# A decoder on one core: routing sums moved to TensorE, causal masks issued ahead, and GpSimd's part subtractions tied to VectorE's normalised outputs

## The chip, the cores and the metric

The kernel runs on one core of a Trainium2 chip. A core has five engines that each execute their own instruction stream and meet through semaphores only: TensorE (PE, matrix products into PSUM), VectorE (DVE), ScalarE (ACT), GpSimd (POOL) and SyncE (SP, which here issues DMA transfers). The metric is the device time of one execution in microseconds, as the median of several runs; lower is better.

## The reference, cut to what matters

The reference is a decoder in f32 on `x` of 16 batches x 128 tokens x 128 features, with a layer norm after each block:

```python
x = layernorm(x + self_attention(x))              # 16 heads of 8, keys and values from a latent of 32
x = layernorm(x + rope_causal_attention(x, ctx))  # 16 heads of 8
x = layernorm(x + routed_ffn(x))                  # only the best 15 of 128 tokens of a batch
x = layernorm(x + wide_attention(x))              # 16 heads of 64
x = layernorm(x + masked_attention(x, ctx))       # 16 heads of 8, key mask multiplies the scores
x = layernorm(x + recurrence(x))                  # gates, a scan over the 16 batches
```

The router gives each token the weight `x @ router_w + router_b`; the largest weights of a batch are chosen, and the chosen tokens go through a small block with attention among themselves and an MLP.

## The kernel before

The blocks follow each other. `small_head_attention` (L273) runs twice: as layer 0 with 32 units (16 batches of self-attention, `self0`, then 16 of the roped causal cross-attention, `cross0`), where it also routes the second stage's outputs, and as layer 1 with 16 units (`cross1` with a key mask), where it also runs the recurrence. Between them stand `routed_ffn` (L874) and `wide_head_attention` (L1243).

Inside `small_head_attention` every engine has a function `slot(t)` and executes it for t = -8, -7, ... in the order written; one slot advances a software pipeline by one unit (a batch). Unit t has its scores in slot t, its shifted scores in slot t+1, its values in t+2, its normalised outputs in t+3, its output projection in t+4, its layer norm in t+5.

The 16 heads have only 8 features each, so queries and keys are split into three bf16 parts, high, middle and low, which are stacked with their products' partners in the rows of one operand, six terms in all. For each pair of units: ACT writes `high` (L605), POOL subtracts it (`rest`, L845), ACT writes `middle` from it (L652), POOL subtracts that (`low`, L851), and SP copies six terms into the stacked operand by DMA (`stack`, L369: one transfer for `high`, three that need `middle`, two that need `low`). In the kernel before `rest` of a pair b, b+1 is made in slot b-4, and `middle`, `low` and their transfers belong to slot b-3. For units with a key mask POOL also multiplies the keys by it (L837, odd slots, ahead of the subtraction in the same slot).

The scores of a unit are computed twice. PE writes them for the row maxima, in two halves g of 8 heads (L409); DVE reduces each half (L696), and splits the 16 maxima of a token into three bf16 parts with four small instructions (L705, L707, L709, L711, all reading and writing SBUF). PE transposes these parts (`mT`, L566), ACT copies them (L668), and PE then writes the transposed scores minus the maxima (L422, L427), which ACT turns into exponentials (L584). In causal stages PE first writes the masks into the banks (L398), two products for each half of each kind of scores; they stand just ahead of the half's scores. DVE normalises a unit's outputs in the slot's first half (L728, semaphore `on_ready`); the second half of the maxima and the split follow.

Routing in layer 0: POOL multiplies the normalised x by the router's row (L820), DVE sums the products over the features (L754) and adds the router's bias (L756); a slot later PE spreads the weights over the partitions (L496), DVE compares each with each (L763, L765), sums the comparisons (L771) and makes a one-hot selection (L773); PE multiplies x and the attention mask with it (L501).

In `routed_ffn` each instruction's wait is a named semaphore; the values' weighted sum over 15 slots is one DVE reduce over a transposed view (L1072, `vsum`). In `wide_head_attention` a slot covers one unit of two halves of 8 heads; PE's slot contains, in this order, a second k projection, values of an earlier unit, the two V projections (L1360, L1366) and the first half's scores (L1294). DVE's maximum (L1446) and subtraction into `P` (L1449) follow those.

Of the kernel before, what the change touches and what calls it, by code (L numbers as in the profile page):

```python
# [6 lines left out]
ALU = mybir.AluOpType  # L7
# [64 lines left out]
def one(t, i):  # L72
# [42 lines left out]
        ("c_rw_row", "L0_ffn_router_w_row", D), ("c_rb", "L0_ffn_router_b", 1), ("r_bo", "L1_ffn_bo", D)]  # L115
# [157 lines left out]
def small_head_attention(nc, name, banks, sb, X, stages, own_outputs=None, later_loads=None, late_loaded=None):  # L273
# [8 lines left out]

    N = B * len(stages)
# [6 lines left out]
    others_ps, chosen_ps = banks[:, 7, 2 * S:3 * S], xr_ps[:, 0:2 * TOP].rearrange("p (n c) -> p n c", n=2)  # L290
# [36 lines left out]
    with ExitStack() as ctx:  # L327
# [6 lines left out]
        if any("key_mask" in w for w in stages):  # L334
# [12 lines left out]
            sem("rstd_ready"), sem("x_new"))  # L347
        if steps:
            xr_done, xr_ready, gates_done, gates_ready, terms, c_ready = (
                sem(n) for n in ("xr_done", "xr_ready", "gates_done", "gates_ready", "terms", "c_ready"))  # L350
        if routes:
            weighed, weight_step, others_done, compared, rank_step, chosen_done, chosen_ready, scaled = (
                sem(n) for n in ("weighed", "weight_step", "others_done", "compared", "rank_step", "chosen_done",
                                 "chosen_ready", "scaled"))
# [6 lines left out]
        def routed(b):  # L361
            return routes and N - B <= b < N

        @block.sync
        def _(sp):
# [7 lines left out]
            def slot(t):  # L373
                b = t + 4
# [18 lines left out]
        def _(pe):  # L393
# [100 lines left out]
            def others_spread(z):  # L494
                pe.wait_ge(weight_step, 2 * z + 2)
                nc.tensor.transpose(others_ps, sb["wt"][:, z:z + 1].to_broadcast([S, S]), sb["ident"][:])\  # L496
                    .then_inc(others_done, 1)

            def chosen(z):
                pe.wait_ge(rank_step, 2 * z + 2)  # L500
                nc.tensor.matmul(chosen_ps[:, 0, :], X[:, z, :], sb["sel"][:, z, :], start=True, stop=True)  # L501
                nc.tensor.matmul(chosen_ps[:, 1, :], sb["amask"][:, min(z, MB - 1), :], sb["sel"][:, z, :],
                                 start=True, stop=True).then_inc(chosen_done, 1)

            def slot(t):
# [4 lines left out]
                for g in range(2):  # L510
                    if has(t):
                        causal_mask(t, g, S_ps, "causal", max_ready)
                    if has(i):
# [12 lines left out]
                    if routed(t - 7):  # L526
                        pe.wait_ge(compared, 2 * (t - 7 - (N - B)) + 2)
# [6 lines left out]
                    if routed(zg):  # L534
# [1274 lines left out]
```

## Time and profile before

| | us |
|---|---|
| median of 3 runs | 747.28 |
| lowest and highest | 746.85 to 749.71 |
| the profiled execution | 750.55 |
| its span, first to last instruction | 748.5 |

The profiled execution had a mean granted TensorE clock of 0.912. In its span of 748.5 us PE was busy 574.2 us (77%), DVE 514.9 (69%), ACT 384.6 (51%) and POOL 300.7 (40%). In the rows below times are us from the start of the span unless they are marked ns, and L12 is line 12 of the kernel before. `banks` is PSUM, `PEld` the weight load of TensorE, `SPq` the issue of a DMA by SyncE. A bracket behind an instruction holds the idle time of its engine just ahead of it and the instruction that ended it.

### The profile page before, as it was taken

How to read it: one execution, taken by the hardware profiler on the slowest of the kernel's cores; microseconds unless marked ns; L12 is line 12 of the kernel's file. 1: busy time of each engine (PE TensorE's matmuls, PEld its weight loads, DVE VectorE, ACT ScalarE, POOL GpSimd, SP SyncE). 2: the span in 40 equal slices, each digit the busy share in tenths (PEclk: the TensorE clock that was granted, in tenths of full speed). 3: DMA queues.
4: the chain of work that ended last, by engine and by line, in shares of the span. 5: the costliest groups of instructions: out<-in, count | busy, mean ns of one | idle time of the engine just before them, and what ended most of it. 6: DMA issues, size and time to landing. Idle time of an engine off the chain costs nothing. (4 is left out here: it accounts for less than half of the span.)

```text
span 748.5 us, 18854 instructions
## 1 busy us (share of the span) xinstructions
PE 574.2 (77%) x7190; PEld 458.8 (61%) x7190; DVE 514.9 (69%) x1179; ACT 384.6 (51%) x789; POOL 300.7 (40%) x512
## 2 busy tenths in 40 slices
PE   1578789998988573537999999999996578778860
PEld 1356677666655462326887787787785356667750
DVE  5468887677887569466577777767764467777637
ACT  1467666555544200125666667657653356656633
POOL 1324566454533330022345454454545424443425
PEclk9889999999999687578999999999999579999995
DMA  4455553222110000000000000000000323121001
GB/s 132 113 156 171 143 150 87 61 64 51 44 37 4 0 1 0 0 11 4 8 6 4 7 4 4 7 4 4 2 2 1 84 51 79 44 51 38 3 0 57
DMA packets 43514, 31.55 MB, mean 42 GB/s; under 512 B 2992, under 2 KB 41648, under 8 KB 42800
## 3 DMA queue, kind: packets, MB, share of 16 engines
q1 hardware_dynamic: 43008, 30.25, 15.3%
q8 instruction: 49, 0.80, 0.4%
q10 hardware_dynamic: 432, 0.29, 0.2%
q14 instruction: 25, 0.20, 0.1%
HBM read 9.56 MB, written 1.05 MB: 14 GB/s over the span
## 5 line engine op out<-in xcount | busy, mean ns | idle before, releaser
L696 DVE TENSOR_REDUCE mx<-banks 128x8 f32<-128x1024 f32 x96 | 117.4, 1223 | 76.3 <-PE banks L409 76.3
L1509 POOL TENSOR_TENSOR P<-P,rinv 128x1024 f32<-128x1024 f32 x32 | 60.7, 1898 | 96.4 <-DVE rinv L1458 96.4
L1321 PE MATMUL banks<-xT,loaded_last 128*128 128x128 f32 x512 | 70.4, 291 | 0.4 <-ACT xT L1433 0.4
L1321 PEld LDWEIGHTS banks<-xT,loaded_last 128*128 128x128 f32 x512 | 65.0, 204 | 2.5 <-ACT xT L1433 0.7
L584 ACT ACTIVATE PT<-banks 128x1024 f32<-128x1024 f32 x48 | 49.3, 1027 | 31.7 <-PE banks L427 31.6
L584 ACT ACTIVATE P<-banks 128x1024 f32<-128x1024 f32 x48 | 49.3, 1027 | 27.1 <-PE banks L427 27.1
L1390 ACT ACTIVATE PT<-banks 128x1024 f32<-128x1024 f32 x32 | 32.8, 1025 | 56.8 <-PE banks L1302 56.8
L1398 ACT ACTIVATE QW<-banks,d_qbs,d_qs 128x128 f32<-128x128 f32 x128 | 48.1, 460 | 19.4 <-PE banks L1321 19.4
L427 PE MATMUL banks<-big,minus 64*128 64x128 bf16 x768 | 56.1, 223 | 0.0
L845 POOL TENSOR_TENSOR big<-big 128x512 f32<-128x512 f32 x24 | 27.8, 1157 | 69.6 <-ACT big L605 69.2
L1454 DVE TENSOR_REDUCE rsum<-P 128x8 f32<-128x1024 f32 x32 | 39.0, 1220 | 22.2 <-ACT P L1385 22.2
L802 POOL TENSOR_TENSOR ve<-mv,eps 128x1 f32<-128x1 f32 x48 | 10.8, 224 | 101.1 <-DVE mv L739 101.1
L566 PE MATMUL banks<-identb,mxb 128*128 128x128 bf16 x48 | 10.6, 222 | 49.3 <-DVE mxb L711 49.3
L1294 PEld LDWEIGHTS banks<-KW,QW 64*128 64x128 f32 x512 | 31.4, 187 | 27.0 <-issue 23.1
L1294 PE MATMUL banks<-KW,QW 64*128 64x128 f32 x512 | 37.2, 284 | 12.0 <-DVE P L1449 12.0
L1446 DVE TENSOR_REDUCE mx<-banks 128x8 f32<-128x1024 f32 x32 | 39.1, 1222 | 9.3 <-PE banks L1294 9.3
L1449 DVE TENSOR_TENSOR P<-banks,mx 128x1024 f32<-128x1024 f32 x32 | 39.2, 1224 | 4.4 <-PE banks L1302 2.2
L566 PEld LDWEIGHTS banks<-identb,mxb 128*128 128x128 bf16 x48 | 4.6, 97 | 60.2 <-issue 49.8
L422 PE MATMUL banks<-KW 64*128 64x128 bf16 x544 | 40.3, 225 | 0.3
L427 PEld LDWEIGHTS banks<-big,minus 64*128 64x128 bf16 x768 | 38.9, 98 | 0.0
L1385 ACT ACTIVATE P<-P 128x1024 f32<-128x1024 f32 x32 | 34.1, 1066 | 8.5 <-DVE P L1449 8.5
L851 POOL TENSOR_TENSOR big<-big 128x512 bf16<-128x512 f32 x24 | 27.8, 1157 | 23.8 <-ACT big L652 23.8
(310 smaller groups left out, 1614.4 us busy)
## 6 DMA issues: line engine op xcount, KB each, us to landing
KW<-big SPq DMA_DIRECT2D x102, 128.0 KB, 2.6
VW<-big SPq DMA_DIRECT2D x42, 128.0 KB, 2.6
loaded_last<-in_last_dram SPq DMA_DIRECT2D x2, 768.0 KB, 5.1
loaded_late<-in_late_dram SPq DMA_DIRECT2D x1, 1026.0 KB, 5.6
loaded_late<-in_late_dram SPq DMA_DIRECT2D x1, 1025.5 KB, 5.5
ctx<-in_ctxT_dram SPq DMA_DIRECT2D x1, 1024.0 KB, 5.1
QW<-in_repeat_dram SPq DMA_DIRECT2D x1, 1024.0 KB, 5.1
kmask<-in_mask_BxS_ik_dram SPq DMA_DIRECT2D x1, 1024.0 KB, 5.3
```

Source lines behind the costliest of these rows:

```text
L422: nc.tensor.matmul(T_ps[:, j, e * S:(e + 1) * S], st[rows, 4 * g + e, 1, cols], st[rows, 4 * g + e, 0, cols], start=not causal, stop=False ...
L427: last = nc.tensor.matmul(T_ps[:, j, e * S:(e + 1) * S], sb["minus"][rows, 4 * g + e, :], sb["mT"][rows, b % 2, :], start=False, stop=True ...
L584: nc.scalar.activation(probs[b % 2][:, u, :, :].rearrange("p h q -> p (h q)"), T_ps.rearrange("p a c -> p (a c)"), ACT.Exp).then_inc(exp_r ...
L696: nc.vector.tensor_reduce(sb["mx16"][:, :, 4 * g:4 * g + 4], S_ps.rearrange("p j (e k) -> p j e k", k=S), op=ALU.max, axis=AX.X).then_inc( ...
L1294: last = nc.tensor.matmul(S_ps[:, e, a * S:(a + 1) * S], sb["QW"][rows, p, HP * u + a, :], keys[rows, p, HP * u + a, :], start=True, stop= ...
L1321: last = nc.tensor.matmul(bank[:, e * S:(e + 1) * S], weight[:, pair * 128:(pair + 1) * 128], sb["xT"][:, q, :], start=True, stop=True)
L1385: nc.scalar.activation(sb["P"][:, u, :, :], sb["P"][:, u, :, :], ACT.Exp).then_inc(exp_ready, 1)
L1398: last = nc.scalar.activation(sb["QW"][:, q, pair, :], (bank_a, bank_b)[c][:, e * S:(e + 1) * S], ACT.Identity, bias=sb["d_qbs"][:, pair:p ...
L1446: nc.vector.tensor_reduce(sb["mx"][:], unit, op=ALU.max, axis=AX.X).then_inc(max_ready, 1)
L1449: nc.vector.tensor_tensor(sb["P"][:, u, :, :], unit, bc(sb["mx"][:], 2, S), ALU.subtract)\
L1454: nc.vector.tensor_reduce(sb["rsum"][:, u, :], sb["P"][:, u, :, :], op=ALU.add, axis=AX.X)\
L1509: nc.gpsimd.tensor_tensor(sb["P"][:, u, :, :], sb["P"][:, u, :, :], bc(sb["rinv"][:, u, :], 2, S), ALU.mult).then_inc(p_ready, 1)
```

## The change

Six edits, of which most are in `small_head_attention`:

- Routing: the product with the router's row, the sum over the features and the sum of the comparisons are taken from GpSimd and VectorE. PE transposes the normalised x, ACT copies it (`xr`), and PE multiplies it with the router's column; the comparisons are written as bf16 with the roles of the two tokens exchanged, and PE multiplies them with a column of ones. VectorE adds the bias and copies the counts. The chain is one slot longer. PE's product with the attention mask moves to the FFN's start, where ScalarE copies its result.
- Masks: the products of the first half (g = 0) are issued at the end of the slot before, ahead of the mT transpose.
- Subtractions: `rest` moves from slot b-4 to b-3 and `low` from b-3 to b-2, and both wait until VectorE has normalised the slot's outputs. ScalarE's `middle` goes to the end of its slot, SP's two transfers of `low` to the start of slot b-2.
- FFN: the reduce of the values becomes four VectorE additions and one of GpSimd.
- Wide attention: the first half's scores are issued ahead of the two V projections.
- Setup: a column of ones and an inverted causal mask are made ahead of VectorE's memsets of the stacks.

```diff
+                b = t + 2
+                if has(b) and t % 2 == 0:
+                    sp.wait_ge(low_ready, b // 2 + 1)
+                    stack(b, range(4, 6))
                 b = t + 4
                 if has(b) and t % 2 == 0:
                     sp.wait_ge(rows_zeroed, 3)
@@ -381,8 +393,6 @@
                 if has(b) and t % 2:
                     sp.wait_ge(middle_ready, b // 2 + 1)
                     stack(b, range(1, 4))
-                    sp.wait_ge(low_ready, b // 2 + 1)
-                    stack(b, range(4, 6))
...
-            def others_spread(z):
-                pe.wait_ge(weight_step, 2 * z + 2)
-                nc.tensor.transpose(others_ps, sb["wt"][:, z:z + 1].to_broadcast([S, S]), sb["ident"][:])\
-                    .then_inc(others_done, 1)
+            def ranking(t):
+                z = t - 6 - (N - B)
+                if 0 <= z < B:
+                    pe.wait_ge(xr_ready, z + 1)
+                    nc.tensor.matmul(weight_ps, sb["xr"][:], sb["c_rw"][:], start=True, stop=True).then_inc(rank_products, 1)
+                if 0 <= z - 1 < B:
+                    pe.wait_ge(weight_ready, z)
+                    nc.tensor.transpose(others_ps, sb["wt"][:, z - 1:z].to_broadcast([S, S]), sb["ident"][:])\
+                        .then_inc(rank_products, 1)
+                if 0 <= z - 2 < B:
+                    pe.wait_ge(compared, 2 * z)
+                    for k in range(2):
+                        last = nc.tensor.matmul(counts_ps[:, k:k + 1], sb["compared"][:, k, :], sb["oneb"][:],
+                                                start=True, stop=True)
+                    last.then_inc(rank_products, 1)
 
             def chosen(z):
                 pe.wait_ge(rank_step, 2 * z + 2)
-                nc.tensor.matmul(chosen_ps[:, 0, :], X[:, z, :], sb["sel"][:, z, :], start=True, stop=True)
-                nc.tensor.matmul(chosen_ps[:, 1, :], sb["amask"][:, min(z, MB - 1), :], sb["sel"][:, z, :],
-                                 start=True, stop=True).then_inc(chosen_done, 1)
...
                 for g in range(2):
-                    if has(t):
+                    if has(t) and g:
                         causal_mask(t, g, S_ps, "causal", max_ready)
-                    if has(i):
+                    if has(i) and g:
                         causal_mask(i, g, T_ps, "causal_t", exp_ready)
...
                     if routed(t - 7):
-                        pe.wait_ge(compared, 2 * (t - 7 - (N - B)) + 2)
+                        pe.wait_ge(weight_ready, t - 7 - (N - B) + 1)
+                    if routed(t - 8):
+                        pe.wait_ge(compared, 2 * (t - 8 - (N - B)) + 4)
+                    if routed(t - 9):
+                        pe.wait_ge(rank_step, 2 * (t - 9 - (N - B)) + 1)
...
-                    if routed(zg):
-                        others_spread(zg - (N - B))
+                    if routes:
+                        ranking(t)
...
+                if has(t + 1):
+                    causal_mask(t + 1, 0, S_ps, "causal", max_ready)
+                if has(t):
+                    causal_mask(t, 0, T_ps, "causal_t", exp_ready)
                 if has(t):
                     pe.wait_ge(max_part, 4 * t + 4)
...
-                if has(t + 3) and not even:
-                    pair = (t + 3) // 2
-                    act.wait_ge(rest_ready, pair + 1)
-                    nc.scalar.activation(parts[:, pair % 2, 1:5:3, :], rest[:], ACT.Copy).then_inc(middle_ready, 1)
...
+                if routed(zx):
+                    act.wait_ge(xr_done, zx - (N - B) + 1)
+                    after(act, rank_products, ranked(t))
+                    nc.scalar.activation(sb["xr"][:], xr_ps, ACT.Copy).then_inc(xr_ready, 1)
+                if routed(t - 8):
+                    chosen_out(t - 8 - (N - B))
...
+                if has(t + 3) and not even:
+                    pair = (t + 3) // 2
+                    act.wait_ge(rest_ready, pair + 1)
+                    nc.scalar.activation(parts[:, pair % 2, 1:5:3, :], rest[:], ACT.Copy).then_inc(middle_ready, 1)
...
+                if routes and ranked(t) > ranked(t - 1):
+                    dve.wait_ge(rank_products, ranked(t))
                 if routed(zg):
-                    comparisons(zg - (N - B))
+                    weight(zg - (N - B))
+                if routed(t - 7):
+                    comparisons(t - 7 - (N - B))
+                if routed(t - 8):
+                    nc.vector.tensor_copy(sb["counts"][:, t - 8 - (N - B), :], counts_ps).then_inc(rank_step, 1)
...
+            def weight(z):
+                nc.vector.tensor_scalar(sb["wt"][:, z:z + 1], weight_ps, sb["c_rb"][:], None, ALU.add).then_inc(weight_ready, 1)
 
             def comparisons(z):
                 own = sb["wt"][:, z:z + 1]
-                dve.wait_ge(others_done, z + 1)
-                dve.wait_ge(weight_step, 2 * z + 2)
-                after(dve, rank_step, 2 * z)
-                nc.vector.tensor_tensor(sb["XG"][:, 0, :], others_ps, own.to_broadcast([S, S]), ALU.is_ge)\
+                dve.wait_ge(weight_ready, z + 1)
+                dve.wait_ge(compared, 2)
+                nc.vector.tensor_tensor(sb["compared"][:, 0, :], others_ps, own.to_broadcast([S, S]), ALU.is_le)\
                     .then_inc(compared, 1)
-                nc.vector.scalar_tensor_tensor(out=sb["XG"][:, 1, :], in0=others_ps, scalar=own, in1=sb["upper"][:],
-                                               op0=ALU.is_equal, op1=ALU.mult).then_inc(compared, 1)
-
-            def ranks(z):
+                nc.vector.scalar_tensor_tensor(out=sb["compared"][:, 1, :], in0=others_ps, scalar=own,
+                                               in1=sb["causalf"][:], op0=ALU.is_equal, op1=ALU.mult).then_inc(compared, 1)
...
+                nc.vector.memset(sb["oneb"][:], 1.0).then_inc(compared, 1)
+                nc.vector.tensor_scalar(sb["causalf"][:], sb["causalf"][:], 0.0, None, ALU.is_equal).then_inc(compared, 1)
...
-                if routed(v):
-                    z = v - (N - B)
-                    pool.wait_ge(x_new, v + 1)
-                    after(pool, weight_step, 2 * z)
-                    nc.gpsimd.tensor_tensor(sb["fg"][:], X[:, z, :], sb["c_rw_row"][:], ALU.mult).then_inc(weighed, 1)
...
-                b = t + 4
-                if has(b) and t % 2 == 0:
+                b = t + 3
+                if has(b) and t % 2:
                     pair = b // 2
+                    if has(n):
+                        pool.wait_ge(on_ready, n + 1)
                     pool.wait_ge(high_ready, pair + 1)
                     after(pool, middle_ready, pair)
                     after(pool, low_ready, pair)
                     nc.gpsimd.tensor_tensor(rest[:], QK[:, pair % 2, :, :], parts[:, pair % 2, 0:4:3, :], ALU.subtract)\
                         .then_inc(rest_ready, 1)
-                b = t + 3
-                if has(b) and t % 2:
+                b = t + 2
+                if has(b) and t % 2 == 0:
                     pair = b // 2
+                    if has(n):
+                        pool.wait_ge(on_ready, n + 1)
                     pool.wait_ge(middle_ready, pair + 1)
                     nc.gpsimd.tensor_tensor(parts[:, pair % 2, 2:6:3, :], rest[:], parts[:, pair % 2, 1:5:3, :],
...
+            for m in range(MB):
+                end = B if m == MB - 1 else m + 1
+                last = nc.tensor.matmul(banks[4][:, m * TOP:end * TOP], sb["amask"][:, m, :],
+                                        sel_flat[:, m * TOP:end * TOP], start=True, stop=True)
+            last.then_inc(ev["masks_u"], 1)
...
+            out_of("masks_u", banks[4][:, 0:SLOTS], sb["umask"][:], "u_ready")
...
+            pool.wait_ge(ev["v1_prod"], nth["v1_prod"])
+            nc.gpsimd.tensor_tensor(keys[:, 0:4, :], keys[:, 0:4, :], keys[:, 4:8, :], ALU.add)\
+                .then_inc(ev["v_early"], 1)
...
-            for part in range(len(PARTS)):
-                dve.wait_ge(ev[f"v{part}_prod"], nth[f"v{part}_prod"])
-            total(sb["vsum"][:], keys[:, 0:KC, :].rearrange("p j c -> p c j"), "v_sum")
+            dve.wait_ge(ev["v3_prod"], nth["v3_prod"])
+            tt(keys[:, 8:11, :], keys[:, 8:11, :], keys[:, 12:15, :], ALU.add, "v_late")
+            dve.wait_ge(ev["v_early"], nth["v_early"])
+            dve.wait_ge(ev["v_late"], nth["v_late"])
+            tt(keys[:, 0:4, :], keys[:, 0:4, :], keys[:, 8:12, :], ALU.add, "v_fours")
+            dve.wait_ge(ev["v_fours"], nth["v_fours"])
+            tt(keys[:, 0:2, :], keys[:, 0:2, :], keys[:, 2:4, :], ALU.add, "v_twos")
+            dve.wait_ge(ev["v_twos"], nth["v_twos"])
+            tt(sb["vsum"][:], keys[:, 0, :], keys[:, 1, :], ALU.add, "v_sum")
...
                     values(r, 0, q)
+                if has(n):
+                    scores(n, 0, q)
...
-                    scores(n, 0, q)
```

## Rows read from the trace of the kernel before

**Rows 1.** Busy time by stretch: length, PE, PEld, DVE, ACT, POOL, clock, DMA, GB/s

```profile
128.90:200.90 72.00, 65.16 (x1055) 46.78 (x1055) 54.47 (x149) 40.35 (x81) 38.45 (x76) 1.00 0.24 57
...
595.00:679.00 84.00, 65.00 (x1059) 53.26 (x1059) 58.58 (x126) 50.36 (x113) 31.22 (x54) 0.87 0.24 59
```

**Rows 2.** TensorE's waits by releaser, 125.5 to 236 (us, times, longest)

```profile
PE banks L566 <- DVE mxb L711: 11.2, 16, 0.8
```

**Rows 3.** Split maxima by stretch: length, PE, PEld, DVE, clock, DMA

```profile
31.30:125.50 94.20, 3.56 (x16) 1.55 (x16) 16.83 (x64) 0.91 0.54 152
125.50:258.00 132.50, 3.46 (x16) 1.54 (x16) 11.18 (x64) 0.96 0.16 38
595.00:725.00 130.00, 3.62 (x16) 1.56 (x16) 20.88 (x64) 0.91 0.18 44
```

**Rows 4.** The same view, five odd slots of layer 1 together

```profile
sum 22.00, PE 1.15 PEld 0.49 DVE 8.98; mean PE 0.23 PEld 0.10 DVE 1.80
```

**Rows 5.** Timeline of layer 1, 643 to 647, GpSimd and VectorE (start, duration)

```profile
644.62 0.73 POOL L837 TENSOR_TENSOR big<-big,kmask 128x256 f32<-128x256 f32 x1 [3.71 <-ACT big L592]
...
645.31 1.15 POOL L851 TENSOR_TENSOR big<-big 128x512 bf16<-128x512 f32 x1
645.41 1.08 DVE L711 TENSOR_TENSOR mxb<-mx_left,mxb 128x16 bf16<-128x16 f32 x1
```

**Rows 6.** Timeline of the self stage, 113 to 117, VectorE

```profile
113.97 0.29 DVE L728 TENSOR_TENSOR ON<-banks,rden 128x128 f32<-128x128 f32 x1
115.03 1.22 DVE L696 TENSOR_REDUCE mx<-banks 128x8 f32<-128x1024 f32 x1 [0.77 <-PE banks L409]
```

**Rows 7.** The transfers of the stacks: issue (ns) and landing

```profile
L369 SPq DMA_DIRECT2D KW<-big x102: 550/618/1303, 25.4 to 680.4; - x102
...
DMA to landing us min/median/max: 2.4/2.6/4.1
```

**Rows 8.** Timeline of TensorE, first scores of two consecutive slots of the self stage

```profile
117.50 0.40 PE L409 MATMUL banks<-KW 64*128 64x128 bf16 x8
...
123.20 0.40 PE L409 MATMUL banks<-VW 64*128 64x128 bf16 x8
```

**Rows 9.** Timeline of cross0, 161.7 to 165.8, TensorE and ScalarE

```profile
164.38 0.22 PE L566 MATMUL banks<-identb,mxb 128*128 128x128 bf16 x1 [0.79 <-DVE mxb L711]
164.55 0.59 PE L398 MATMUL banks<-causal,identb 128*128 128x512 bf16 x2
...
164.64 0.28 ACT L668 ACTIVATE big<-banks 128x128 bf16<-128x128 bf16 x1 [0.59 <-PE banks L566]
...
165.51 0.40 PE L409 MATMUL banks<-VW 64*128 64x128 bf16 x8
```

**Rows 10.** Groups of instructions: the products of the chosen tokens (busy, mean ns)

```profile
L501 PE MATMUL banks<-sel,X 128*128 128x16 f32 x32 | 5.6, 251 | 0.7 <-DVE sel L773 0.7
```

**Rows 11.** Groups of instructions by form (busy us, mean ns)

```profile
L1072 DVE TENSOR_REDUCE vsum<-big 128x256 f32<-128x3840 f32 x1 | 6.7, 6654 | 0.1
L1069 DVE TENSOR_TENSOR big<-x,slot_w 128x1024 f32<-128x1024 f32 x2 | 2.4, 1220 | 0.0
L1069 DVE TENSOR_TENSOR attended<-vsum,rmax 128x256 f32<-128x256 f32 x1 | 0.4, 426 | 0.0
L1509 POOL TENSOR_TENSOR P<-P,rinv 128x1024 f32<-128x1024 f32 x32 | 60.7, 1898 | 96.4 <-DVE rinv L1458 96.4
```

**Rows 12.** Wide attention, 450 to 455: TensorE and VectorE; last, TensorE's waits

```profile
450.66 1.12 PE L1360 MATMUL banks<-loaded_last,xT 128*128 128x512 f32 x2
...
452.57 1.16 PE L1294 MATMUL banks<-KW,QW 64*128 64x128 f32 x16
453.05 0.18 DVE L1496 BATCH_NORM_AGGREGATE mv<-bn 128x2 f32<-128x6 f32 x1
453.78 1.23 DVE L1446 TENSOR_REDUCE mx<-banks 128x8 f32<-128x1024 f32 x1 [0.56 <-PE banks L1294]
...
PE banks L1294 <- DVE P L1449: 7.8, 14, 0.6
```

More of the change, by code:

```diff
@@ L347, in small_head_attention @@
             sem("rstd_ready"), sem("x_new"))
+        if steps or routes:
+            xr_done, xr_ready = sem("xr_done"), sem("xr_ready")
         if steps:
[L349 to L350 removed]
+            gates_done, gates_ready, terms, c_ready = (
+                sem(n) for n in ("gates_done", "gates_ready", "terms", "c_ready"))
         if routes:
[L352 to L353 removed]
+            rank_products, weight_ready, compared, rank_step, chosen_done, chosen_ready, scaled = (
+                sem(n) for n in ("rank_products", "weight_ready", "compared", "rank_step", "chosen_done",
                                  "chosen_ready", "scaled"))
@@ L362, in routed, with ranked @@
             return routes and N - B <= b < N
+        def ranked(t):
+            return sum(min(max(t - 6 - (N - B) + 1 - k, 0), B) for k in range(3))
         @block.sync
@@ L570, in slot @@
                     nc.tensor.transpose(ONT_ps, sb["ON"][:], sb["ident"][:]).then_inc(ont_done, 1)
-                if steps and has(zx):
+                if routed(t - 8):
+                    chosen(t - 8 - (N - B))
+                if steps and has(zx) or routed(zx):
                     pe.wait_ge(x_new, zx + 1)
                     nc.tensor.transpose(xr_ps, X[:, zx % B, :], sb["ident"][:]).then_inc(xr_done, 1)
-                if routed(t - 7):
-                    chosen(t - 7 - (N - B))
             for t in slots_of:
@@ L923, in _ @@
         def _(pe):
-            chosen, umask = sb["xsu"][:, 0, :], sb["xsu"][:, 1, :]
+            chosen, umask = sb["xsT"][:], sb["umask"][:]
             for t in range(NT):
@@ L939, in _ @@
             for t in range(NT):
+                last = nc.tensor.transpose(banks[0][:, t * 128:(t + 1) * 128], sel_flat[:, t * 128:(t + 1) * 128],
+                                           sb["ident"][:])
+            last.then_inc(ev["selected_t"], 1)
+            pe.wait_ge(ev["u_ready"], nth["u_ready"])
+            for t in range(NT):
                 last = nc.tensor.matmul(banks[6][:, t * 128:(t + 1) * 128], umask[:, t * 128:(t + 1) * 128],
@@ L942, in _ @@
             last.then_inc(ev["dense_mask"], 1)
-            for t in range(NT):
-                last = nc.tensor.transpose(banks[0][:, t * 128:(t + 1) * 128], sel_flat[:, t * 128:(t + 1) * 128],
-                                           sb["ident"][:])
-            last.then_inc(ev["selected_t"], 1)
             pe.wait_ge(ev["tokens_ready"], nth["tokens_ready"])
@@ L1367, in slot @@
                         .then_inc(v_done, 1)
-                if has(n):
-                    scores(n, 0, q)
                 if has(i):
```

57 lines of the change are left out of this document (25 added, 32 removed), and 1 row of the table vector.

## Prediction

> **What bounds the kernel now.** I read the page first, then a table of busy time by stage, then in each stage the waits of TensorE (PE) by releaser, and last the instructions of a few slots on every engine. The page names no single bound: PE is busy 77% of the span. The stage table separates two kinds of stretch [rows 1]. In the roped cross-attention PE is busy 65.16 of 72 us at a granted clock of 1.00, so what counts there is the order of PE's work and its few gaps. In the last attention PE is busy 65.00 of 84 us at a mean clock of 0.87, and there the gaps count. The waits name the gap: PE stands before the transpose of the maxima (L566) until VectorE's last split instruction L711, 11.2 us in 16 slots around cross0 [rows 2]. VectorE's four split instructions per slot show why [rows 3]: 64 of them cost 11.18 us in the middle stretch (0.175 each), but 16.83 in the self stage and 20.88 in layer 1, so 5.65 and 9.70 us too much. A timeline shows what they wait on [rows 5]: GpSimd's subtraction L851 runs from 645.31 to 646.46, VectorE's L711 takes 1.08 instead of 0.175 and ends at 646.49. An instruction of VectorE with SBUF operands lasts until the GpSimd instruction beside it is over.
>
> **Part 1, GpSimd's subtractions.** 24 pairs, each with a `rest` (L845) and a `low` (L851) of 1.15 us [rows 5]. Before, each starts when its input is there, often during the split. After, each waits `on_ready`: in the slot of [rows 6] VectorE finishes ON at 114.26 and is in L696, which reads PSUM, until 116.25. A subtraction from 114.26 ends at 115.4, ahead of the split. In the self stage the excess of 5.65 goes, less 0.4 that I set aside for slots in which PE has other work: **-5.2**. In layer 1 the odd slots stay: the key mask stands ahead of the subtraction in GpSimd's queue and comes just before it (L837 ends at 645.35, [rows 5]), so `rest` will stand where `low` stood. In these five slots (1, 3, 5, 7, 9) 20 split instructions cost 8.98 [rows 4], 5.48 more than 20 × 0.175. Of the other 9.70 - 5.48 = 4.2 I set aside 0.2: **-4.0**. Bounds: 0 if the subtractions hit another instruction, -15.4 if all excess goes.
> What queues behind the wait: on GpSimd the next slot's normalisation, whose input VectorE makes after the split, so nothing. On ScalarE the copy `middle`, moved behind mT, ONT and xT; it would hold the next exponentials only if `rest` were later than those. On SP two transfers of `low` go out a slot later, ahead of the next pair's `high`. Are terms late? `low` done at 115.4, two issues of 0.62 and a landing of 2.6 (worst 4.1) [rows 7] give 119.2 (120.7); the slot that needs them begins with its scores at 123.20 [rows 8], about 122.7 after earlier savings. Margin 2.0 to 3.5 us: **0**.
>
> **Part 2, masks ahead.** In cross0 PE waits with the mT transpose until 164.38, then runs four mask products and starts scores at 165.51: 0.96 us from the first mask's start [rows 9]. Moved ahead they fill the wait, which is 11.2 us in 16 slots [rows 2], 0.79 where it is longest; PE needs the 0.96 anyway, so the gain is the wait, not more. What is late next: the shifted scores want mT's copy by ScalarE (start 164.64, 0.28 long), which the masks covered; with scores and a transpose in between I estimate 0.15 left per slot, 2.4 in all. VectorE does not hold it: the self stage with the same VectorE work has slots of 5.7 [rows 8], and these would fall from about 7.1 (PE busy 65.16 of 72 us in ten of them, [rows 1]) to 6.5. Bounds: -11.2 plus 0 left over, and 0 if the wait merely moves.
> Routing on PE in ten of these slots: in come one X transpose, one product with the router column and two count products; out goes one of the two `chosen` products. One such small product is 0.251 [rows 10]; taken as the price of each, three more net are 0.75 per slot as upper bound, 0 as lower (they could fall into what is left of waits). Counts are bf16 with one column, so I take 0.2: +2. The new waits stand well: PE's before the transposes of O are on VectorE's instructions of the slot before; VectorE's on `rank_products`, with the second maximum and the split queued behind it, is on products that PE issues ahead of that maximum's scores; 0 each. VectorE loses two reduces and gains a copy, GpSimd loses a product; neither is the bound here, 0, and a small gain is not excluded. Together -11.2 + 2.4 + 2 = **-6.8** (bounds -11.2 and +7.5). The routing chain ends a slot later in an extra slot at the drain, but after x's normalisation, where only short copies follow: 0 ± 1. Two small VectorE instructions more stand ahead of the memsets that gate the first transfers: 2 × 0.175 = **+0.35**.
>
> **Part 3, the FFN's sum.** One reduce of 3,840 elements into 256 takes 6.65 us alone on the path [rows 11]. After: VectorE adds 768, 1024, 512 and 256 elements. The rows give 1.22 for 1024 and 0.426 for 256 [rows 11]; on the line between, 0.95 and 0.69. Sum 3.29, with three hand-overs 3.5; GpSimd's first add of 1024 (a 1024-element GpSimd product takes 1.90, [rows 11]) starts when the second of four products is done and runs beside the other two, of 1024 and 768 elements, by the same line 2.17, so it is hidden. That is 6.65 - 3.5 = 3.15 saved; four products of 0.25 and a ScalarE copy of 0.28 [rows 9, 10] new at the FFN's start may push its tables up to 1 us later; other work stands ahead of their reader, so I take a quarter: **-2.9** (bounds -0.2, if GpSimd's 1.90 and the 1 us both show, and -3.4).
> The Trainium skill speaks against this size: "VectorE: DVE Perf Modes", section on the TRN2 errata, says that SBUF instructions pay a fixed cost each, so that one large instruction beats several small ones. By its 58 cycles plus one per element at 0.96 GHz the reduce would be 4.06 us by estimate, the gain under 1 us, and the whole sum some 724. The row's 6.65 us says that this reduce is dearer, and I hold to the row.
>
> **Part 4, wide attention.** PE's scores(n,0) start at 452.57, behind two V projections that start at 450.66 [rows 12]. VectorE's maximum waits for them 0.56, to 453.78, though it was free at 453.23, and half a slot later PE waits in turn for VectorE's P, 7.8 us in 14 slots [rows 12]. Scores started 1.9 us earlier let the maximum start at 453.2: 0.55 × 14 = 7.7; the wait of PE is 7.8, so it may go nearly whole. The scores need VectorE's copy of k just before, on which PE may then wait a little, 0.05 a slot: **-7.0** (0 if k is late by the whole 0.55, or the wait returns elsewhere; -7.8).
>
> **Sum.** -5.2 - 4.0 - 6.8 + 0.35 - 2.9 - 7.0 = -25.55 on the profiled execution's own 750.55 (span 748.5): 725.0. That execution stood 3.27 above the median 747.28; in its ratio the forecast is 721.8, **722 us**.
>
> **Rivals.**
> (A) *Order is not the limit.* The gap in cross0 and in the wide stage belongs to a loop through VectorE and ScalarE; moved masks and scores only make PE wait elsewhere. For it: VectorE is busy 54.47 of 72 us there. Against: PE is busy 90%. It takes back 6.8 + 7.0, less 1 for what still falls off: about 735.
> (B) *Collisions only move.* GpSimd comes to its subtraction late in the slot (rope add and XB stand before it), and runs into the split again. The Trainium skill, "SBUF — State Buffer", section "SBUF: two separate sides", has whichever engine starts first keep a shared port for its whole instruction; by that rule an instruction of VectorE could also hold GpSimd. No row here shows the latter. In [rows 6] there are 0.85 us between the subtraction's end and the split. If half of 9.2 returns and `rest` delays ScalarE, 7 is lost: 729.
> (C) *More clock.* With gaps gone PE keeps the higher level longer. A mean clock of 0.87 over 84 us [rows 1], with a lower level of half the full one, means 0.13 × 2 × 84 = 22 us at the lower level; that work at the higher one takes 11 less. Three quarters of that: 714.
> (D) *Slower.* Terms arrive too late: `low` is copied and issued a slot later, and PE waits at the scores' `stacked` semaphore. Margin 2.0 to 3.5. It decides from a delay of 4.5 us beyond what I reckon, for then each of some 24 pairs costs over 1.15 us, together 28: 750 and more. No landing took over 4.1 [rows 7].
> (E) *A and B together:* 743, or about no change.
>
> **Chances.** Forecast 0.55 (own range 714 to 730), A 0.15, B 0.11, C 0.11, E 0.04, D 0.04. 0.5% is 3.7 us, about what a measurement of this kernel tells from no change. Faster is forecast, A, B, C: 0.92; within: 0.04; slower: 0.04. The range 710 to 737 holds the forecast, B, most of A and of C.
>
> **What would show it.** VectorE's split at 0.175 each in the self stage, at 0.25 or more in layer 1's odd slots; PE's wait before L566 near nil in cross0, mask lines ahead of it; the maximum of the wide stage without its 0.56 wait; four adds of 3.3 us where the reduce stood; no wait of PE on `stacked` after the start. The prediction is wrong if such a wait appears in every second slot, if PE's L566 wait returns as one on the mT copy, or if ScalarE waits for GpSimd's `rest` at the slot's end.

## The result

The changed kernel takes 738.75 us at the median of four runs, against 747.4 for the kernel before: a ratio of 0.9855 with a 95% interval of 0.9808 to 0.9902. It is faster by about 11 us, or 8.7 between the two medians. The forecast was 722, with a range of 710 to 737, so the sign is right, the gain less than half of the forecast, and the median just outside the range. Its runs also scatter more, from 732.87 to 739.84. The profiled execution is the fastest of them, 732.87 us, with a span of 731.1.

The page of the kernel after, its span, the busy time of the engines and the slices of TensorE's clock:

```profile
span 731.1 us, 19000 instructions
PE 578.0 (79%) x7226; PEld 465.8 (64%) x7246; DVE 490.4 (67%) x1168; ACT 386.7 (53%) x806; POOL 295.5 (40%) x497
PEclk9999999999999596769999999999998569999975
```

VectorE lost 24 us of work, PE gained 4. Where the time went is read between marks that both kernels have. The table below is worked out from the profiles: from the starts of the maxima transposes of slots 0, 15, 31 (layer 0), 32 and 47 (layer 1), the start of the FFN's first copy (`tokens`) and the end of its last output. A drain is the end of a layer's pipeline, in which no new unit enters. "After 2" is a second profiled execution of the unaltered changed kernel (first experiment); "forecast" is the prediction's terms.

| stretch | before | after | after 2 | forecast |
|---|---|---|---|---|
| start to slot 0 | 36.01 | -0.07 | 0.00 | +0.35 |
| slots 0 to 15, `self0` | 86.49 | -7.54 | -5.50 | -5.2 |
| slots 15 to 31, `cross0` | 112.70 | -5.25 | -5.25 | -6.8 |
| drain of layer 0, slot 31 to `tokens` | 24.05 | **+7.31** | **+7.32** | 0 ± 1 |
| FFN, `tokens` to its last output | 71.34 | -6.27 | -2.68 | -2.9 |
| wide attention, to slot 32 | 269.33 | -6.92 | -6.90 | -7.0 |
| layer 1, slots 32 to 47 | 103.86 | -1.52 | -3.80 | -4.0 |
| drain of layer 1 and recurrence, to the end | 44.69 | +2.87 | +1.95 | 0 |

In "after 2" four terms come within 0.3 us of the forecast. One row stands apart in both: the drain of layer 0, forecast at nothing, costs 7.3 us more. The whole column of "after 2" misses the forecast by 10.7 us, and that is this drain (7.3), the end (1.95) and cross0 (1.55), the other rows nearly cancelling out.

VectorE's split instructions, the same view as [rows 3] for the kernel after (length, PE, PEld, DVE, clock, DMA):

```profile
31.30:117.90 86.60, 3.57 (x16) 1.54 (x16) 11.18 (x64) 1.00 0.57 158
117.90:244.00 126.10, 3.52 (x16) 1.54 (x16) 11.17 (x64) 0.97 0.18 44
577.00:705.00 128.00, 3.61 (x16) 1.55 (x16) 16.51 (x64) 0.89 0.19 44
```

The self stage fell from 16.83 to 11.18 us, 0.175 each: no collision is left there. Layer 1 fell from 20.88 to 16.51; what remains above 11.2 is 5.3 us, the odd slots that were expected to stay (5.48). Such a slot, VectorE and GpSimd, as in [rows 5]:

```profile
626.12 0.73 POOL L866 TENSOR_TENSOR big<-big,kmask 128x256 f32<-128x256 f32 x1 [4.26 <-ACT big L621]
...
626.80 1.15 POOL L876 TENSOR_TENSOR big<-big 128x512 f32<-128x512 f32 x1
626.91 1.08 DVE L745 TENSOR_TENSOR mxb<-mx_left,mxb 128x16 bf16<-128x16 f32 x1
```

`rest` (L876) now stands where `low` stood, right behind the key mask, and L745 ends with it.

TensorE's waits tell the rest: first cross0 from 120 to 174, then 174 to 190, then the drain from 222 to 254 (us in total, times, longest):

```profile
PE banks L408 <- issue: 0.9, 5, 0.2
```

```profile
PE banks L522 <- DVE sel L804: 2.0, 2, 1.2
```

```profile
PE banks L522 <- DVE sel L804: 7.6, 8, 1.8
PE banks L508 <- ACT xr L709: 1.6, 3, 0.7
```

The wait on the split (11.2 us in [rows 2]) is gone, and none on the mT copy has come in its place. A new wait appears where routing begins: L522, the product `chosen` with the selection, on L804, VectorE's selection. In the drain it takes 7.6 us in 8 waits. In the drain of the kernel before (235 to 259) the same wait was short:

```profile
PE banks L501 <- DVE sel L773: 0.7, 1, 0.7
```

The timeline of slot 24, PE and VectorE:

```profile
174.11 0.22 PE L595 MATMUL banks<-identb,mxb 128*128 128x128 bf16 x1
...
174.66 0.69 DVE L785 TENSOR_TENSOR big<-banks,rope 128x512 f32<-128x512 f32 x1 [0.27 <-issue]
...
175.27 0.28 DVE L804 TENSOR_SCALAR sel<-loaded_constants,counts 128x16 f32<-128x16 f32 x1
...
175.61 0.39 PE L522 MATMUL banks<-sel,X 128*128 128x16 f32 x2 [1.17 <-DVE sel L804]
...
176.10 0.40 PE L419 MATMUL banks<-KW 64*128 64x128 bf16 x8
```

PE is done with the slot's other transposes at 174.44; behind the product with the selection stand only the x transpose and then the next scores (L419). It stands 1.17 us for a selection that VectorE makes last in its slot, behind the split, the norm's statistics and the rope product. In the drain the same dependence closes a ring; one round of it, from selection to selection:

```profile
236.14 0.26 DVE L804 TENSOR_SCALAR sel<-loaded_constants,counts 128x16 f32<-128x16 f32 x1
...
236.46 0.61 PE L522 MATMUL banks<-sel,X 128*128 128x16 f32 x2 [0.89 <-DVE sel L804]
...
236.91 0.45 PE L604 MATMUL banks<-loaded_constants,X 128*128 128x128 f32 x1
...
237.65 0.27 ACT L709 ACTIVATE xr<-banks 128x128 f32<-128x128 f32 x1
...
238.07 0.56 PE L508 MATMUL banks<-loaded_late,xr 128*128 128x1 f32 x2 [0.71 <-ACT xr L709]
...
239.65 0.29 DVE L755 TENSOR_TENSOR Y<-banks,XB 128x128 f32<-128x128 f32 x1 [3.24 <-PE banks L560]
239.85 0.21 DVE L790 TENSOR_SCALAR wt<-banks,loaded_rows 128x1 f32<-128x1 f32 x1
...
240.96 0.26 DVE L804 TENSOR_SCALAR sel<-loaded_constants,counts 128x16 f32<-128x16 f32 x1
```

Selection, product, x transpose, copy, router product, weight, comparisons, selection: four hand-overs in sequence, 4.82 us for one round. They are not all of one batch; they hang together because each engine runs its instructions in order. VectorE's weight, for one, also stands behind the addition L755, which waits for the output projection that TensorE issues behind the router's products.

The FFN's adds in place of the reduce of [rows 11]:

```profile
283.64 3.27 DVE L1110 TENSOR_TENSOR big<-big 128x768 f32<-128x768 f32 x3
286.94 0.43 DVE L1110 TENSOR_TENSOR vsum<-big 128x256 f32<-128x256 f32 x1
```

```profile
281.69 2.35 POOL L1097 TENSOR_TENSOR big<-big 128x1024 f32<-128x1024 f32 x1 [16.76 <-DVE big L1197]
```

From 283.64 to the next instruction at 287.40 VectorE takes 3.76 us, where the reduce took 6.65. GpSimd's add ends at 284.04, ahead of its reader, which starts at 284.95 in the group's second place. The group's first add, of 768, took 1.21 us where the prediction's line has 0.95; it ran beside the end of GpSimd's add, and no run has it alone. In the wide attention TensorE's wait for P falls as the following row says, from 7.8 us in [rows 12]:

```profile
PE banks L1341 <- DVE P L1496: 3.8, 14, 0.5
```

### The profile page after: what moved, and what is told of

Its sections match the earlier page's. It is cut to its first block and busy times, and to the rows that moved or that the text cites. A ratio compares the mean times of both kernels' runs of the same rounds, so it can differ in the third digit from the quotient of the medians.

```text
span 731.1 us, 19000 instructions
## 1 busy us (share of the span) xinstructions
PE 578.0 (79%) x7226; PEld 465.8 (64%) x7246; DVE 490.4 (67%) x1168; ACT 386.7 (53%) x806; POOL 295.5 (40%) x497
## 5 line engine op out<-in xcount | busy, mean ns | idle before, releaser
L1368 PE MATMUL banks<-xT,loaded_last 128*128 128x128 f32 x512 | 68.7, 286 | 0.4 <-ACT xT L1480 0.4
L1368 PEld LDWEIGHTS banks<-xT,loaded_last 128*128 128x128 f32 x512 | 63.4, 199 | 2.5 <-ACT xT L1480 0.7
L836 POOL TENSOR_TENSOR ve<-mv,eps 128x1 f32<-128x1 f32 x48 | 10.7, 224 | 119.7 <-DVE mv L779 119.7
L876 POOL TENSOR_TENSOR big<-big 128x512 f32<-128x512 f32 x24 | 27.8, 1158 | 33.0 <-ACT big L634 22.4
L1341 PEld LDWEIGHTS banks<-KW,QW 64*128 64x128 f32 x512 | 31.4, 187 | 14.2 <-issue 11.9
L1359 PE MATMUL banks<-PT,VW 128*64 128x128 f32 x512 | 35.0, 279 | 1.1 <-ACT OT L1459 1.1
L1349 PEld LDWEIGHTS banks<-loaded_constants,P 128*128 128x128 f32 x256 | 29.5, 141 | 8.4 <-issue 8.4
```

Source lines behind the costliest of these rows:

```text
L1341: last = nc.tensor.matmul(S_ps[:, e, a * S:(a + 1) * S], sb["QW"][rows, p, HP * u + a, :], keys[rows, p, HP * u + a, :], start=True, stop= ...
L1359: last = nc.tensor.matmul(O_ps[e * HW:(e + 1) * HW, a * S:(a + 1) * S], values_sb[:, p, HP * u + a, e * HW:(e + 1) * HW], sb["PT"][:, u, H ...
L1368: last = nc.tensor.matmul(bank[:, e * S:(e + 1) * S], weight[:, pair * 128:(pair + 1) * 128], sb["xT"][:, q, :], start=True, stop=True)
```

## Experiments

Each ratio is to the kernel before, timed beside it: its median was 748.29 us for experiments 1 to 4, 748.91 for 5 to 8 and 748.58 for 9 and 10.

**1. The changed kernel again.** No edit.

> The changed kernel unaltered, for the spread of its time and the place of its low-clock stretches. The theories for where the missing gain went: (T1) TensorE's product with the selection, chosen(t-8), waits in its slot for a selection that VectorE makes last in the same slot, so a drain slot is one round PE, VectorE, PE, ScalarE; (T2) the chain is simply a slot longer and has more small products; (T3) it is only the clock, which was at its lower level from 235.9 us on. From the last maxima transpose of layer 0 to the FFN's first copy the changed kernel took 31.4 us, the kernel before 24.1. T1 and T2: 31.4 again, within 1 us. T3: it moves by several us with the place of the low-clock stretch. Total 733 to 740.

Measured: 736.32 us (733.11 to 740.98), ratio 0.9844 (0.9808 to 0.988). The drain took 31.37 us, after 31.36: it doesn't move. The stretch at the lower clock that begins in it lasted 30.7 us this time, from 236.6, and 20.5 before; but of the drain itself it covered about as much, 19.2 us against 17.8, so this run alone does not settle T3.

**2. `chosen` one slot later.**

```diff
-    slots_of = range(-8, N + (8 if routes else 6))
+    slots_of = range(-8, N + (9 if routes else 6))
...
-    if routed(t - 8):
-        chosen(t - 8 - (N - B))
+    if routed(t - 9):
+        chosen(t - 9 - (N - B))
```

The waits on ScalarE and PE that belong to it move along.

> The changed kernel with chosen one slot later (t-9) and one more slot at the end, so that it uses the selection of the slot before. T1: TensorE's wait on the selection (2.0 us in slots 24 and 25, and more in each drain slot) goes, drain slots of 2.5 to 3.5 instead of 3.5 to 4.9, one slot of 1.3 more: the drain falls from 31.4 to 26 to 28, and 5 to 8 us less than the changed kernel in all. T2: a slot longer again, so 0 to 2 us more. T3: no change within 2 us.

Measured: 723.84 us (723.57 to 725.32), ratio 0.9671 (0.9646 to 0.9695), 12.5 us less than experiment 1: more than T1 said, and the opposite of T2, though the chain is another slot longer. The drain took 25.10 us, cross0 102.50 instead of 107.45. Of the waits in the drain (219 to 245) this is left on the selection:

```profile
PE banks L522 <- DVE sel L804: 0.2, 1, 0.2
```

The clock was at its lower level from 232.1 to 256.0 here too: it fell 13.1 us after slot 31's maxima transpose and covered 12.0 us of the drain. In the first profile it fell 13.5 us after that transpose. From then on both drains ran at the lower clock, and the next three rounds, from selection to selection, took 4.82, 3.47 and 3.50 us there, and 3.30, 1.61 and 2.69 us here. So the clock isn't what made the drain long: T3 falls.

**3. The selection made early in VectorE's slot.**

```diff
                     nc.vector.tensor_copy(sb["counts"][:, t - 8 - (N - B), :], counts_ps).then_inc(rank_step, 1)
+                    selected(t - 8 - (N - B))
...
-                if routed(t - 8):
-                    selected(t - 8 - (N - B))
```

> The changed kernel with the selection made by VectorE directly after the counts, ahead of the second maximum, the split and the rope product. T1: TensorE's wait at slots 24 and 25 goes (2 to 2.5 us) and each of about six drain slots gets 0.3 to 0.5 shorter: 4 to 5 us less than the changed kernel. T2 and T3: no change within 1.5 us.

Measured: 731.71 us (730.64 to 734.28), ratio 0.9785 (0.9758 to 0.9813), 4.6 us less than experiment 1, as T1 said. Its split of the gain tells the two places apart: cross0 104.73 (-2.7; the wait of slots 24 and 25 is gone), drain 30.02 (-1.4). In the drain the ring stays closed, only one link shorter (221 to 250):

```profile
PE banks L522 <- DVE sel L803: 6.3, 6, 1.5
```

**4. All parts but routing.** The kernel before, with the other edits of the change and the router's sums where they were.

> The kernel before with all parts of the change except routing (masks ahead, subtractions moved, four adds, scores ahead of the projections). T1 and T2: the drain is back at 24 us and the slots 24 to 26 lose their extra 2 us: 6 to 9 us less than the changed kernel, about 0.975 of the kernel before. T3: the drain stays above 28 where the clock is low in it, and the time is that of the changed kernel within 2 us.

Measured: 719.78 us (716.32 to 721.61), ratio 0.9602 (0.9574 to 0.963). The drain took 23.63, cross0 104.36, layer 1 99.69. So the routing edit alone, on top of the others, costs 16.5 us at the median: more than the 6 to 9 that T1 and T2 expected. Between the profiled executions of experiments 1 and 4 it is 13.8, of which the drain has 7.7, cross0 3.1, the FFN 2.1 and the rest small differences of the other stretches.

**5 to 7. One part alone on the kernel before.** The masks (the first half's products also leave the loop over the halves, as in the change):

```diff
+                if has(t + 1):
+                    causal_mask(t + 1, 0, S_ps, "causal", max_ready)
+                if has(t):
+                    causal_mask(t, 0, T_ps, "causal_t", exp_ready)
                 if has(t):
                     pe.wait_ge(max_part, 4 * t + 4)
```

> The kernel before with the masks moved ahead and nothing else. By the prediction's terms: TensorE's wait of 11.2 us ahead of the maxima transpose in cross0 goes, 2.4 are left over on the mT copy: -8.8, a ratio of 0.988. Rival A (the order is not the limit): within 1 us of the kernel before.

Measured: 737.68 us (735.78 to 741.81), ratio 0.9858 (0.9831 to 0.9884). Cross0 104.35, -8.35 against the forecast of -8.8 without routing. What is left there of the 11.2 us is not a wait on the mT copy. Part of it is one of the moved masks (L398) on VectorE's maximum (125 to 228):

```profile
PE banks L398 <- DVE mx L700: 1.5, 4, 0.4
```

The subtractions, with `middle` and the transfers of `low`, as in the change:

> The kernel before with GpSimd's subtractions, ScalarE's middle copy and SyncE's low transfers moved, and nothing else. By the prediction's terms -5.2 in the self stage and -4.0 in layer 1, together -9.2, a ratio of 0.988; VectorE's 64 split instructions in the self stage back at 11.2 us. Rival B (collisions only move): -2 or less, and the split still above 14 us there.

Measured: 743.68 us (738.61 to 745.95), ratio 0.9919 (0.9891 to 0.9948). In its profile the self stage loses 6.52 and layer 1 2.22, 8.7 together, and the split is down to its undisturbed cost (31.3 to 119):

```profile
31.30:119.00 87.70, 3.55 (x16) 1.54 (x16) 11.17 (x64) 0.98 0.57 156
```

Of the forecast's 9.2 the ratio shows 6.1: 4 us come back elsewhere in the profile, 2.73 of them after the last maxima transpose, where no instruction changed. Another 1.4 come back between the wide attention's last output and slot 32, where layer 1's pipeline fills: 20.20 us before, 21.64 here. GpSimd's first `rest` of the layer, before and then here:

```profile
587.90 1.15 POOL L845 TENSOR_TENSOR big<-big 128x512 f32<-128x512 f32 x1 [0.80 <-ACT big L605]
```

```profile
582.25 0.72 POOL L839 TENSOR_TENSOR big<-big,kmask 128x256 f32<-128x256 f32 x1 [1.80 <-ACT big L594]
582.93 1.15 POOL L849 TENSOR_TENSOR big<-big 128x512 f32<-128x512 f32 x1
```

Before, it started as soon as `high` was there; moved, it stands behind the next pair's key mask, whose keys come later. The wide attention's last output ended at 579.71 and 573.06, so `rest` comes 9.87 us behind it instead of 8.19, and the transfers of the terms that depend on it go out later. In every run with the subtractions moved as in the change this stretch took 21.6 to 22.2 us.

The wide attention's scores ahead of its V projections:

> The kernel before with the wide attention's first scores ahead of the two V projections, and nothing else. By the prediction's term -7.0, a ratio of 0.991. Rival A: within 1 us of the kernel before.

Measured: 741.26 us (737.76 to 743.5), ratio 0.9896 (0.9869 to 0.9922), -7.8 for a forecast of -7.0. The wait for P was 3.8 us there (357 to 551), as above.

**8. Layer 1's subtraction ahead of the key mask**, on top of experiment 4:

```diff
+                b = t + 3
+                if has(b) and t % 2:
+                    ... (rest, as in the change)
+                b = t + 5
                 if has(b) and "key_mask" in stage(b) and t % 2:
...
-                b = t + 3
-                if has(b) and t % 2:
-                    ... (rest)
```

> All parts of the change but routing, and in layer 1's odd slots GpSimd's subtraction ahead of the key mask. If the collision alone sets these five slots: VectorE's split falls from about 1.8 to 0.9 us in each and they get some 1 us shorter, 5 us in all, so 715. Rival: ScalarE's copy of the outputs, which TensorE waits for next, holds half of it, as in the even slots: 2 to 3 us, so 717 to 718. Rival: the key mask takes the subtraction's place in the collision: no change from 719.8.

Measured: 708.85 us (707.74 to 710.57), ratio 0.9468 (0.9447 to 0.949), 10.9 less than experiment 4: twice what the collision alone was to bring. Between the profiles it is 11.9: 7.8 in layer 1, 2.4 in the stretch to slot 32, nearly all of it behind the wide attention's last output, where `rest` no longer stands behind a key mask (22.19 us, now 20.11), and 1.3 after the last maxima transpose. An odd slot of it:

```profile
610.67 0.72 POOL L854 TENSOR_TENSOR big<-big,kmask 128x256 f32<-128x256 f32 x1 [2.17 <-ACT big L598]
```

```profile
610.83 0.60 DVE L715 CAST mxb<-mx_left 128x16 bf16<-128x16 f32 x1
611.46 0.18 DVE L717 TENSOR_TENSOR mxb<-mx_left,mxb 128x16 bf16<-128x16 f32 x1
```

```profile
611.78 0.22 PE L572 MATMUL banks<-identb,mxb 128*128 128x128 bf16 x1 [1.22 <-DVE mxb L717]
```

Only the key mask still collides, for 0.4 us; the slot is 0.9 shorter. The five odd slots are 3.8 shorter together, where 5 was expected; the even slots 34, 40 and 42, each right behind an odd one, are another 4.0 shorter. Layer 1 as a whole fell by 7.8 us, from 99.69 to 91.89, and these two windows (experiment 4, then 8; length, PE, PEld, DVE, ACT, POOL, clock, DMA) show the other part:

```profile
574.10:673.80 99.70, 81.72 (x1446) 67.67 (x1447) 71.30 (x178) 65.17 (x152) 38.95 (x74) 0.93 0.21 51
```

```profile
571.30:663.20 91.90, 78.60 (x1445) 64.62 (x1446) 66.72 (x178) 64.74 (x152) 37.79 (x73) 0.97 0.22 52
```

The same products keep PE busy 3.1 us less. In experiment 4 the clock was at its lower level from 580.8 to 584.2, 618.3 to 621.8 and 635.4 to 638.8, in just these three even slots, each time from about the end of one of TensorE's waits of 2.1 to 2.6 us for the split. In experiment 8 the longest such wait was 1.6 us, and the clock stayed up from 576.4 to 692.5.

**9 and 10. Repaired routing with the same edit**, and in the second the FFN's mask products behind those of the tables:

```diff
-            tensor="tokens_t qkv masks_u tables "
+            tensor="tokens_t qkv tables masks_u "
```

> The changed kernel with chosen a slot later and, in layer 1's odd slots, the subtraction ahead of the key mask. If the second edit is worth here what it was on top of the old routing (10 to 11 us), 713 to 714, and layer 1 between its first and last maxima transpose takes 91.9 us again. If its worth there came from a clock that happened to stay up, layer 1 takes 95 or more and the total is 717 or more.

Measured: 712.62 us (709.52 to 713.72), ratio 0.9504 (0.9478 to 0.9531), layer 1 92.52. The edit holds its worth on another base.

> The same, and in the FFN the products of the attention masks issued behind those of the tables. If the masks' products ahead of the tables cost the FFN 0.8 us at the upper clock and 1.2 to 2 at the lower one, its first table product on VectorE comes 4.2 us after the tokens' copy instead of 6.1, and the total falls by 1 us. Rival: what follows the tables on VectorE waits for the masks anyway, so the total is the same within 0.5.

Measured: 715.17 us (711.25 to 717.42), ratio 0.9549 (0.9518 to 0.9579): no gain, and 2.55 us more at the median, though the two intervals overlap. The first table product on VectorE came 4.16 us after the tokens' copy as expected, but its next reader waits for the masks (start, duration, wait):

```profile
247.74 0.35 DVE L1134 TENSOR_TENSOR cs_prod<-banks,loaded_constants 128x64 f32<-128x64 f32 x2 [2.54 <-PE banks L968]
...
251.52 0.42 DVE L1111 TENSOR_TENSOR mprod<-banks,loaded_constants 128x256 f32<-128x256 f32 x1 [2.83 <-PE banks L982]
```

The rival was right about the wait, not about its time, the same within 0.5 us: in the profile the FFN took 2.0 us longer than in experiment 9, with the lower clock lasting until 262.4 instead of 255.7. The fastest of all is experiment 8, below both kernels: the change without its routing part, and `rest` ahead of the key mask.

## Why the prediction failed, and where it held

**The step that failed** is in Part 2: "The new waits stand well: PE's before the transposes of O are on VectorE's instructions of the slot before". That is so for those waits, but PE has one more, inside `chosen`, and it was not looked at. Before, `chosen(t-7)` used the selection that VectorE had made in the slot before. After, `chosen(t-8)` uses the one that `selected(t-8)` makes in the same slot, as VectorE's last instruction. So "0 ± 1" for the drain was +7.3, and the routing products' +2 in cross0 was +3.1 (experiment 1 against 4). Experiment 2 shows the cause: with the selection taken a slot later, cross0 loses 4.95 us and the drain 6.3, though it runs one slot more and the same products. It is neither the length (T2) nor the clock (T3). With this one step put right the kernel took 723.84 us, 2 us from the forecast. In cross0 even the sign of the +2 was the wait's: with the wait gone, cross0 is 1.86 us shorter than with the old routing, and the drain 1.5 longer. The routing edit does not pay even so: 723.84 us is 4.1 above experiment 4, with 2.4 of that in the FFN of the profiles. The prediction's own terms for it, +2, +0.35 and a quarter of a microsecond in the FFN, already had it as a loss.

**Setup and the FFN's start.** The FFN's term of -2.9 matches experiment 1 (-2.68), but the stretch is no check of it: experiments 5 to 7, which leave the FFN as it was, have -1.36, -0.10 and -1.84 there, and the first profile has -6.27. The row of the sum is: it gained 6.65 - 3.76 = 2.9 (forecast 3.15). The missing quarter is the first add, 1.21 instead of 0.95. GpSimd's add took 2.35 us instead of 1.90 and was still done ahead of its reader. By the estimate from the Trainium skill, "VectorE: DVE Perf Modes", section on the TRN2 errata, the gain was to be under 1 us; the measurement decides for the row. The mask products at the start were set down at 0.25 us. From `tokens` to the last rope sum it took 11.03 us in experiment 1, all of it at the lower clock, and 9.80 in experiment 4, with 5.1 us of it at the lower clock; in the first profile, with the mask products and 2.7 us at the lower clock, it took 9.28. So they cost something only where the lower clock covers the stretch; no run has it all at the lower clock without them, which leaves 1.2 us an estimate. Experiment 10 shows that they can't simply step back.

**Masks, scores, subtractions.** The masks held in size: -8.35 without routing (forecast -8.8). The self stage's -5.2 was too small: -5.50 in experiment 1, -7.54 in the first profile, -6.5 to -6.6 in the other runs with the subtractions moved. These differ in a single step, from slot 1 to slot 2 (6.49, 4.44 and 5.4 to 5.5 us). In the others the lower clock stands there, from about 44 to 48; the first profile shows none, and the clock's record of experiment 1 begins behind it.

The wide attention's -6.9 for -7.0 is partly luck. In experiment 1 it had gained 8.4 us up to its last output, 2.6 of them before its first output, where nothing was forecast; 1.5 were then lost again where layer 1 fills (experiment 6). PE's wait for P fell by 4.0 us, and not by nearly all of its 7.8.

Layer 1's -4.0 is not shown by its time. With the subtractions moved as in the change the stretch lost 1.5 to 4.2 us, but experiments 5 and 7, which leave it as it was, lost 2.5 and 0.9. What is shown is the split, 4.4 us less. How much time the moved subtractions brought layer 1 before experiment 8 changed their place, less the 1.4 us and more lost at its entry, stays open. That its odd slots would stay was right in place and size (5.3 of 5.48 us). The prediction's "so nothing" for what queues on GpSimd, and its 0 for late terms, failed at this entry.

Rivals A and B fall: in the changed kernel's cross0 no wait takes the masks' place, and the self stage has no collision left. That an instruction of VectorE lasts until GpSimd's is over (L745 ends at 627.99, L876 at 627.95) agrees with the lock in the Trainium skill, "SBUF — State Buffer", section "SBUF: two separate sides"; no run here shows VectorE holding GpSimd.

**Rival D** did not occur in the running pipeline: PE waits for the stacked terms only where the two layers start, in both kernels. What it feared came once, the 1.4 us at layer 1's entry, and not in every pair.

**The clock**, rival C, was priced as a gain only. After the last maxima transpose the changed kernel took 2 to 3 us more, as these two rows of the same stretch of the recurrence show (before, then after: length, busy times, clock):

```profile
721.00:730.00 9.00, 3.99 (x32) 3.38 (x30) 1.59 (x7) 3.49 (x14) 0.45 (x1) 1.00 0.00 0
```

```profile
700.80:710.00 9.20, 5.44 (x28) 4.88 (x26) 1.57 (x6) 2.44 (x10) 0.45 (x1) 0.65 0.00 0
```

The lower clock covered 15.1 us of that end before, 27.6 in the first profile and 22.6 in experiment 1. What decides whether the clock stays up there stays open: with the same instructions the end took 44.7 us before and in experiments 5, 7 and 8, where the lower clock covered 15.4 to 15.8, and 45.3 to 47.4 in the other experiments.

Experiment 4 is the check on the sum: without routing the terms are -5.2 - 4.0 - 8.8 - 2.9 - 7.0 = -27.9, in the ratio of the medians some 720, and it took 719.8. That it comes so close is luck in part: in its profile the self stage lost 1.3 us and the FFN 1.9 more than the terms, and the start, the wide stretch and the end took 0.5, 0.6 and 1.3 more.

## What to carry to other kernels

In a pipeline written out slot by slot, ask of every wait on another engine in which slot, and at which place of that engine's slot, the value is made. One made last in the same slot costs a stall in the steady state and turns the drain, where no other work covers it, into a ring of hand-overs; one slot more of delay was worth 12.5 us here, though it made the chain longer. And price a drain from its rounds, not from the instructions that were added. Before a stretch's difference is taken for an edit's worth, look at the same stretch in a kernel that leaves it alone: layer 1 differed by up to 2.5 us without an edit.

## What the runs showed of the hardware that had not been expected

- Taking away waits of about 2 us on TensorE went together with more clock: layer 1's granted clock rose from 0.93 to 0.97 and its products took 78.60 us instead of 81.72, in an edit worth 10.9 us whose collision had been priced at 5.
- A GpSimd add of 1,024 f32 from two full operands took 2.34 to 2.35 us in every run that has it, where a GpSimd product of that size with a broadcast factor takes 1.90 in the wide attention; the subtractions of 512 took 1.16, half of the add.
- The changed kernel's runs differ by up to 1% (733.11 to 740.98) with unequal clocks (0.889 to 0.915), and those with `chosen` a slot later by 0.25% (723.57 to 725.32).
